# A new issue order on all five engines of a gated-delta attention and MoE kernel

## The diff under test

Every function, instruction, buffer and semaphore wait is kept; only the lists of calls are permuted, on SyncE, GpSimd, ScalarE, VectorE and TensorE. Of its parts:

- TensorE issues the projections of slot 3 (a_kv, a_g, a_q) ahead of the first inverse (i_Mt(0, ...), i_Y(0, ...)), not between its steps.
- late_consts, w_down_cut (ScalarE) and w_down_rest (GpSimd) stand later; zero_first stands behind the second a_rstd_pow; router_mm and score_mm stand later on TensorE.
- In the recurrence, b_rhs of the next chunk mostly stands ahead of b_o on TensorE and VectorE, b_qw often ahead of b_s, and b_p often ahead of b_state.
- VectorE's f_pick2(1) to f_pick2(3), count_others and TensorE's f_mm are spread between other steps; slot 7's first two chunks are issued inside the last inverse (3, 0).

```diff
@@ -336,8 +336,8 @@
...
-            x_load(2); x_load(3); x_load(4); x_load(5); l_out(0); l_in(0); t_out(0); t_in(0); x_load(6); l_out(1)
-            l_in(1); x_load(7); t_out(1); t_in(1); x_own(); l_out(2); l_in(2); t_out(2); t_in(2); l_out(3); l_in(3)
+            x_load(3); x_load(2); x_load(4); l_out(0); l_in(0); x_load(5); t_out(0); t_in(0); l_out(1); x_load(7)
+            x_load(6); l_in(1); t_out(1); t_in(1); x_own(); l_out(2); l_in(2); t_out(2); t_in(2); l_out(3); l_in(3)
...
@@ -484,15 +484,15 @@
...
-            a_rstd_pow(slot[0]); cut_projections(); zero_first(); a_rstd_pow(slot[1]); far_spread(); router_lo()
-            a_values(slot[0]); w_down_rest(); a_rstd_pow(slot[2]); a_qa(slot[0]); i_far(0, 0); a_score_x(slot[1])
...
-            a_values(slot[7]); i_far(3, 1); i_far(3, 0); i_U32(3, 1); i_U32(3, 0); c_rstd_pow(); h_lo(0); h_lo(1)
+            a_rstd_pow(slot[0]); cut_projections(); a_rstd_pow(slot[1]); zero_first(); far_spread(); router_lo()
+            a_values(slot[0]); a_rstd_pow(slot[2]); a_qa(slot[0]); i_U32(0, 0); a_rstd_pow(slot[3]); a_qa(slot[1])
...
+            i_U32(1, 0); i_far(1, 1); a_rstd_pow(slot[6]); w_down_rest(); a_qa(slot[4]); c_bias()
...
+            a_score_x(slot[7]); i_far(3, 1); i_far(3, 0); i_U32(3, 1); i_U32(3, 0); c_rstd_pow(); h_lo(0); h_lo(1)
...
@@ -693,39 +693,38 @@
...
-            a_xn(slot[0]); a_xnT(slot[0]); router_hi(); late_consts(); a_alpha(slot[0]); a_xn(slot[1])
-            a_kss(slot[0], 0); a_kss(slot[0], 1); a_kss(slot[0], 2); a_beta(slot[0]); a_kss(slot[0], 3); w_down_cut()
...
+            a_xn(slot[0]); a_xnT(slot[0]); a_alpha(slot[0]); a_xn(slot[1]); a_kss(slot[0], 0); a_kss(slot[0], 1)
+            a_kss(slot[0], 2); a_beta(slot[0]); a_kss(slot[0], 3); a_g(slot[0]); router_hi(); a_q(slot[0])
...
+            a_g(slot[3]); i_Mt(0, 1); late_consts(); a_q(slot[3]); a_inject(slot[3]); a_kT(slot[3]); a_xnT(slot[4])
+            a_xn(slot[5]); i_Xd(0, 0); i_T32(0, 0); a_alpha(slot[4]); w_down_cut(); i_X32(0, 0); i_Xd(0, 1)
...
@@ -1108,52 +1107,53 @@
...
-            a_kv(slot[2], 1); a_row(slot[2]); a_kv(slot[2], 2); a_kv(slot[2], 3); solve(0); a_betak(slot[2])
-            a_dcol(slot[2]); a_gamT(slot[2]); a_xnT_lo(slot[3]); a_U(slot[2]); i_X8(0); a_row(slot[3])
-            a_norm(slot[6]); a_kv(slot[3], 0); a_kv(slot[3], 1); i_Y(0, 0, 0); a_kv(slot[3], 2); a_kv(slot[3], 3)
...
-            b_p(slot[5], 1); b_o(slot[4], 2); b_rhs(slot[4], 3); b_o(slot[5], 1); b_rhs(slot[5], 2); b_p(slot[4], 3)
-            i_Y(3, 0, 0); b_state(slot[5], 2); b_p(slot[5], 2); b_o(slot[4], 3); f_pick2(0); b_o(slot[5], 2)
-            b_rhs(slot[5], 3); b_score(slot[4]); i_Y(3, 0, 1); f_pick2(1); f_pick2(2); b_p(slot[5], 3); i_Y(3, 0, 2)
-            i_Zc(3, 0); b_o(slot[5], 3); f_pick2(3); b_score(slot[5]); count_others(0, 1, OTHERS - TAIL)
-            b_state(slot[7], 0); b_p(slot[7], 0); b_state(slot[6], 0); b_o(slot[7], 0); b_rhs(slot[7], 1)
...
+            a_kv(slot[2], 2); a_kv(slot[2], 3); a_row(slot[2]); a_dcol(slot[2]); solve(0); a_betak(slot[2])
+            a_xnT_lo(slot[3]); a_norm(slot[5]); a_gamT(slot[2]); a_U(slot[2]); a_kv(slot[3], 0); score_consts()
+            a_kv(slot[3], 1); a_kv(slot[3], 2); a_kv(slot[3], 3); a_betak(slot[3]); i_X8(0); i_Y(0, 0, 0)
...
+            b_o(slot[4], 2); b_p(slot[4], 3); b_o(slot[5], 1); b_o(slot[4], 3); f_pick2(0); i_Y(3, 0, 0)
+            b_state(slot[5], 2); b_p(slot[5], 2); b_o(slot[5], 2); b_rhs(slot[5], 3); i_Y(3, 0, 1); f_pick2(1)
+            i_Y(3, 0, 2); b_p(slot[5], 3); i_Zc(3, 0); b_o(slot[5], 3); f_pick2(2); b_score(slot[5])
+            b_state(slot[7], 0); b_score(slot[4]); b_p(slot[7], 0); b_o(slot[7], 0); b_rhs(slot[7], 1)
+            count_others(0, 1, OTHERS - TAIL); b_state(slot[6], 0); b_p(slot[6], 0); b_p(slot[7], 1)
+            b_state(slot[7], 1); b_o(slot[6], 0); b_rhs(slot[6], 1); f_pick2(3); b_rhs(slot[7], 2); b_p(slot[6], 1)
...
@@ -1433,58 +1433,59 @@
...
-            a_D(slot[2]); a_kT(slot[2]); a_kk(slot[2]); a_T(slot[3]); a_alpha(slot[3]); i_Mt(0, 0); a_kv(slot[3], 0)
-            a_kv(slot[3], 1); i_Y(0, 0, 0); i_Mt(0, 1); a_kv(slot[3], 2); a_kv(slot[3], 3); i_Y(0, 0, 1)
-            a_g(slot[3]); a_q(slot[3]); i_Y(0, 1, 0); i_Y(0, 0, 2); a_D(slot[3]); a_kT(slot[3]); a_T(slot[4])
...
-            i_Y(3, 0, 2); f_mm(3, 1); b_o(slot[5], 3); i_T32(3, 0); b_score(slot[5]); b_w(slot[7], 0); i_X32(3, 0)
-            b_s(slot[7], 0); b_qw(slot[7], 0); i_Z64(3, 0); i_T64(3, 0); i_X64(3, 0); b_w(slot[6], 0)
-            b_s(slot[6], 0); b_qw(slot[6], 0); b_o(slot[7], 0); b_rhs(slot[7], 1); b_w(slot[7], 1); b_o(slot[6], 0)
...
+            a_D(slot[2]); a_T(slot[3]); a_kT(slot[2]); a_kk(slot[2]); a_alpha(slot[3]); a_kv(slot[3], 0)
+            a_kv(slot[3], 1); a_kv(slot[3], 2); a_kv(slot[3], 3); a_g(slot[3]); a_q(slot[3]); i_Mt(0, 0); i_Mt(0, 1)
+            i_Y(0, 0, 0); i_Y(0, 1, 0); i_Y(0, 0, 1); a_D(slot[3]); a_kT(slot[3]); i_Y(0, 0, 2); a_T(slot[4])
...
+            f_mm(3, 1); b_score(slot[5]); i_X64(3, 1); b_score(slot[4]); b_w(slot[7], 0); i_T32(3, 0)
+            b_qw(slot[7], 0); b_s(slot[7], 0); i_X32(3, 0); b_o(slot[7], 0); b_rhs(slot[7], 1); i_Z64(3, 0)
+            i_T64(3, 0); b_w(slot[7], 1); i_X64(3, 0); b_w(slot[6], 0); b_s(slot[7], 1); b_s(slot[6], 0)
+            b_qw(slot[6], 0); b_qw(slot[7], 1); b_o(slot[6], 0); b_rhs(slot[6], 1); b_w(slot[6], 1)
+            b_rhs(slot[7], 2); b_o(slot[7], 1); b_qw(slot[6], 1); b_s(slot[6], 1); b_w(slot[7], 2)
```

More of the change, by code:

```diff
@@ new lines, in _ @@
+            i_X32(0, 1); w_copy(slot[0], 0); i_Z64(0, 1); a_q(slot[4]); i_T64(0, 1); a_kT(slot[4]); i_X64(0, 1)
+            a_xnT(slot[5]); w_copy(slot[1], 0); a_kss(slot[4], 2); a_xn(slot[6]); a_beta(slot[4]); a_kss(slot[4], 3)
+            w_copy(slot[0], 1); a_alpha(slot[5]); i_Mt(1, 0); i_Mt(1, 1); a_inject(slot[4]); w_copy(slot[0], 2)
+            i_Xd(1, 0); i_T32(1, 0); w_copy(slot[1], 1); i_X32(1, 0); w_copy(slot[0], 3); i_Z64(1, 0); i_T64(1, 0)
+            i_X64(1, 0); a_kss(slot[5], 0); a_kss(slot[5], 1); a_kss(slot[5], 2); a_kss(slot[5], 3)
@@ new lines, in _ @@
+            w_copy(slot[2], 0); a_beta(slot[5]); a_g(slot[5]); a_q(slot[5]); a_inject(slot[5]); a_kT(slot[5])
+            w_copy(slot[1], 2); w_copy(slot[2], 1); a_xnT(slot[6]); a_xn(slot[7]); i_Xd(1, 1); i_T32(1, 1)
+            w_copy(slot[2], 2); w_copy(slot[1], 3); a_alpha(slot[6]); i_X32(1, 1); i_Z64(1, 1); i_T64(1, 1)
+            i_X64(1, 1); a_kss(slot[6], 0); a_kss(slot[6], 1); a_kss(slot[6], 2); a_kss(slot[6], 3); a_beta(slot[6])
+            w_copy(slot[3], 0); a_g(slot[6]); w_copy(slot[2], 3); a_q(slot[6]); a_kT(slot[6]); a_xnT(slot[7])
@@ new lines, in _ @@
+            i_Mt(2, 1); a_inject(slot[6]); a_alpha(slot[7]); i_Mt(2, 0); a_kss(slot[7], 0); a_kss(slot[7], 1)
+            w_copy(slot[3], 1); a_beta(slot[7]); a_kss(slot[7], 2); a_kss(slot[7], 3); a_q(slot[7]); a_g(slot[7])
+            a_inject(slot[7]); a_kT(slot[7]); i_Xd(2, 1); i_T32(2, 1); i_Xd(2, 0); i_T32(2, 0); i_X32(2, 1)
+            i_Z64(2, 1); i_X32(2, 0); i_Z64(2, 0); i_T64(2, 1); w_copy(slot[3], 2); c_xnT(); i_T64(2, 0)
+            i_X64(2, 0); w_copy(slot[4], 0); i_X64(2, 1); w_copy(slot[3], 3); c_soft(); c_sigh(0); c_sigh(1)
@@ new lines, in _ @@
+            h_hi(0); i_Mt(3, 1); w_copy(slot[4], 1); h_hi(1); w_copy(slot[5], 0); i_Mt(3, 0); w_copy(slot[4], 2)
+            i_T32(3, 1); w_copy(slot[5], 1); f_out(0, 0); f_out(0, 1); i_Xd(3, 1); i_X32(3, 1); w_copy(slot[4], 3)
+            f_out(1, 0); w_copy(slot[5], 2); f_out(1, 1); i_Z64(3, 1); w_copy(slot[5], 3); f_out(2, 0); f_out(2, 1)
+            i_Xd(3, 0); i_T64(3, 1); f_out(3, 0); i_X64(3, 1); f_out(3, 1); w_copy(slot[7], 0); i_T32(3, 0)
+            i_X32(3, 0); i_Z64(3, 0); i_T64(3, 0); w_copy(slot[7], 1); i_X64(3, 0); w_copy(slot[6], 0)
@@ L730, in _ @@
+            w_copy(slot[6], 1); w_copy(slot[7], 2); w_copy(slot[6], 2); w_copy(slot[7], 3); w_copy(slot[6], 3)
         @engines.vector
@@ L1120, in _ @@
[L1120 to L1124, removed]
@@ L1130, in _ @@
-            b_rhs(slot[2], 1); a_U(slot[5]); b_state(slot[1], 2); b_p(slot[1], 2); a_dcol(slot[5])
-            b_state(slot[2], 1); b_p(slot[2], 1); a_xnT_lo(slot[6]); b_o(slot[1], 2); b_rhs(slot[1], 3)
-            b_o(slot[2], 1); b_rhs(slot[2], 2); solve(2); a_row(slot[6]); b_p(slot[1], 3); b_state(slot[2], 2)
-            b_p(slot[2], 2); b_o(slot[1], 3); a_kv(slot[6], 0); a_kv(slot[6], 1); b_o(slot[2], 2); b_rhs(slot[2], 3)
-            a_kv(slot[6], 2); a_kv(slot[6], 3); b_score(slot[1]); i_X8(2); a_betak(slot[6]); b_state(slot[3], 0)
@@ L1140, in _ @@
-            b_rhs(slot[3], 2); solve(3); b_state(slot[3], 2); b_p(slot[3], 2); c_xn(); b_o(slot[3], 2)
-            b_rhs(slot[3], 3); b_state(slot[4], 0); b_p(slot[4], 0); c_logits(); i_X8(3); c_h(0); b_o(slot[4], 0)
-            b_rhs(slot[4], 1); c_first(); i_Y(3, 1, 0); b_state(slot[4], 1); c_h(1); i_Y(3, 1, 1); b_p(slot[3], 3)
```

(75 more changed lines are left out.)

124 lines of the change are left out of this document (22 added, 102 removed).

## The program it belongs to

```python
x = x + attn(layernorm(x)); x = x + moe(layernorm(x))
# attn: q, k, v = x@W + b; k normalised; alpha, beta, gate sigmoids; per step t:
trans = a_t * (I - b_t * kkT)
S = einsum('bij,bjk->bik', S, trans) + b_t * vkT
o = einsum('bc,bcd->bd', q_t, S) * g_t        # then y = o @ Wo + bo
# moe, all batches in one routing order, top 2 of 8 experts:
position_in_expert = cumsum(expert_mask, axis=0) - 1
expert_mask = expert_mask * (position_in_expert < capacity)
hidden = silu(xf @ w_gate.T)
y = sum over e of combine[:, e:e+1] * (hidden @ w_down[e].T)
```

## The kernel as it stood

| what | value |
|---|---|
| time, median of 3 | 279.67 us |
| profiled execution, slowest core (core 6) | span 277.5 us |
| spans of the eight cores | 269.1 to 277.5 us |
| PE busy | 227.8 us, 82% |
| DVE / ACT / POOL busy | 166.5 / 121.1 / 96.6 us |
| mean granted clock, core 6 | 0.806 |
| chain that ended last | PE 62%, DVE 16%, DMA 8%, SPq 6%, issue 5%, ACT 3% |

### One profiled run, no edit

How to read it: one execution, slowest core, us unless ns; L and a number is a source line. 1 busy time by engine, 2 the same in 40 slices (tenths; PEclk the granted TensorE clock), 3 DMA queues, 4 the chain that set the end, 5 groups by cost and what they waited for, 6 DMA issues and landing times.

```text
span 277.5 us, 4491 instructions; the slowest of 8 cores (269.1 to 277.5 us)
## 1 busy us (share of the span) xinstructions
PE 227.8 (82%) x1457; PEld 199.0 (72%) x1457; DVE 166.5 (60%) x506; ACT 121.1 (44%) x360; POOL 96.6 (35%) x144
## 2 busy tenths in 40 slices
PE   8256785826999999999879999999999992979930
PEld 3145563515988799999769998998999982968830
DVE  4744867574464547368363557535863789944665
ACT  1467556452578455476523565532454132221200
POOL 2755849530552433051003217300351089600000
PEclk9957588685999569999955999757999996556985
DMA  5762011103012211001020001120000000000001
GB/s 136 92 219 76 2 40 44 19 5 76 0 17 48 28 18 38 2 0 22 5 35 12 0 2 15 12 32 11 4 0 0 2 0 1 0 2 0 1 2 38
DMA packets 29576, 7.33 MB, mean 26 GB/s; under 512 B 22864, under 2 KB 29136, under 8 KB 29520
## 3 DMA queue, kind: packets, MB, share of 16 engines
q1 hardware_dynamic: 29552, 7.04, 12.9%
HBM read 6.11 MB, written 1.18 MB: 26 GB/s over the span
## 4 chain that ended last, share of the span: by engine, by line
PE 62%; DVE 16%; DMA 8%; SPq 6%; issue 5%; ACT 3%; DVEq 0%; ACTq 0%
PE psB L1172 24%; PE psI L1172 19%; PE psA L1172 8%; PE psK L1172 8%; DMA earlier<-in_earlier 3%; DMA block<-l_image 2%; DVE store L1075 2%; DVE store L780 1%; DVE product L833 1%; DMA l_image<-U 1%; SPq L308 1%; PE psI L1287 1%; DVE store L1077 1%; DVE store L1073 1%; DVE block_inv L836 1%
## 5 line engine op out<-in xcount | busy, mean ns | idle before, releaser
L1172 PE MATMUL psB<-pT,store 128*128 128x128 f32 x64 | 14.6, 317 | 8.1 <-DVE pT L884 8.1
L1172 PEld LDWEIGHTS psB<-pT,store 128*128 128x128 f32 x64 | 11.3, 221 | 9.2 <-DVE pT L884 8.5
L608 ACT ACTIVATE store<-store 128x128 f32<-128x128 f32 x32 | 9.8, 307 | 18.1 <-DVE store L772 17.8
L514 ACT ACTIVATE w_end<-psB,store 128x128 f32<-128x128 f32 x24 | 8.8, 367 | 18.2 <-PE psB L1172 17.8
L1172 PE MATMUL psI<-Xc,far 128*128 128x32 f32 x128 | 16.0, 269 | 0.0
L473 POOL TENSOR_TENSOR store<-own_space 128x1024 f32<-128x1024 f32 x4 | 9.4, 2349 | 18.9 <-ACT own_space L692 18.5
L1172 PE MATMUL psA<-wkvb_cut,xnT_cut 128*128 128x266 f32 (+1 forms) x48 | 12.3, 376 | 4.3 <-ACT alpha_first L600 3.6
L1172 PEld LDWEIGHTS psI<-Xc,far 128*128 128x128 f32 x128 | 15.6, 192 | 0.2
L400 POOL TENSOR_TENSOR far<-U,far_full 128x512 f32<-128x512 f32 x8 | 10.5, 1317 | 12.2 <-DVE U L820 6.6
L540 ACT ACTIVATE Xf<-Xc 32x128 f32<-32x128 f32 x32 | 9.8, 307 | 10.7 <-DVE Xc L864 10.1
L833 DVE SCALAR_TENSOR_TENSOR product<-block,block_inv 128x1 f32<-128x1 f32 (+6 forms) x28 | 6.4, 230 | 12.9 <-DMA block<-l_image 12.1
(11 more groups left out here) (237 smaller groups left out, 698.9 us busy)
## 6 DMA issues: line engine op xcount, KB each, us to landing
xin<-in_x_slots SPq DMA_DIRECT2D x9, 256.0 KB, 3.0
own_space<-in_w_down_T SPq DMA_DIRECT2D x2, 512.0 KB, 8.9
l_image<-U SPq DMA_DIRECT2D x16, 32.0 KB, 1.7
Z8c<-t_image SPq DMA_DIRECT2D x4, 128.0 KB, 2.4
Z8f<-t_image SPq DMA_DIRECT2D x16, 32.0 KB, 2.4
eye<-in_eye SPq DMA_DIRECT2D x1, 256.0 KB, 4.5
t_image<-in_zeros SPq DMA_DIRECT2D x2, 128.0 KB, 8.2
block<-l_image SPq DMA_DIRECT2D x16, 8.0 KB, 2.0
```

The source lines that it names most:

```text
L514: act.activation(w_end[m][:, :], psB0[m][:, P:2 * P], ACT.Copy, scale=gamT[r][:, c * P + P - 1:c * P + P]).then_inc(S.w_ready[m], 1)
L608: act.activation(ch(qaT[r], c), kvb[r][:, c, 0:P], ACT.Square, accum_out=kss[m][:, c:c + 1]).then_inc(S.kss_ready, 1)
L1172: return nc.tensor.matmul(o, lhsT, r, start=start, stop=stop)
```

## Expected

The prediction took the kernel as bound by TensorE through the middle of the span and by latency in its holes. Its terms summed as 279.7 - 5 - 3 + 1 - 2 = 270.7 us, range 263 to 279 us.

## Measured

Run time went down by 9.2%.

| | before | after |
|---|---|---|
| median, us | 280.35 | 254.71 |
| range, us | 279.11 to 281.09 | 253.27 to 268.86 |
| ratio | | 0.908 (0.901 to 0.915) |
| profiled slowest core, us | 277.5 (core 6) | 251.8 (core 0) |
| its TensorE busy / idle, us | 227.8 / 49.7 | 219.0 / 32.8 |

What follows compares the result with a forecast made beforehand.

Steps and rivals of the forecast that it cites:

- The wait for the first inverse: TensorE, 48 to 66 us: slot 3's projections ahead of the first inverse fill its wait for images, solve and transfers; 5 us gained.
- The gate and query products: Slot 3's gate and query projections, ahead of the first inverse: about 2 us beside 3.0 us of key/value matmuls.
- a remark at the tail: At the end, after idling 5.37 us for pT, TensorE runs 16 us at granted clock 0.50; no separate size.
- The start: Near the start: w_down's rest moved past slot 6's statistics, ScalarE's cut and late constants later; about 3 us returned.
- Beside w_down's rest VectorE is held: In its later place, w_down's rest lies beside work of the full stage; 1 us given back.
- The tail: At the end: picks spread, inverse filled with slot 7's recurrence, against f_pick2(3) inside the recurrence; 2 us net gained.
- The fear that a pick inside the last recurrence costs its length: f_pick2(3) inside the recurrence of slots 7 and 6 counts against the tail's gain; the slower case put 5 us per pick.
- The recurrence's right-hand side ahead of the output product: In the recurrence, the right-hand side goes ahead of the output product; named with the tail, no size of its own.
- The way to a slower kernel: Tail picks and counts stop VectorE, w_down's rest stalls the full stage, clock low: 283 us; chance 0.12 of slower by over 1%.

## Afterwards

### Why the prediction had the direction and not the size

The prediction said 270.7 us, 9 us less; the kernel took 254.71 us, 25.6 us less, below the stated range of 263 to 279 us. The main cause is that TensorE, which takes its instructions in order, waits less: its idle time on the profiled slowest cores went from 49.7 to 32.8 us. Its busy time for the same 1457 matmuls went from 227.8 to 219.0 us, at a mean granted clock of 0.850 after 0.806, and 16.9 + 8.8 = 25.7 us. The experiments show what removed the idle time; what raised the clock stays open.

Means over the eight cores of each profiled execution, in us; idle is the span less TensorE's busy time:

| kernel | span | busy | idle |
|---|---|---|---|
| before | 274.2 | 222.4 | 51.7 |
| before, with the new start alone | 275.4 | 228.4 | 47.0 |
| after | 244.8 | 212.1 | 32.8 |
| after, with the first inverse in its old place | 259.7 | 220.8 | 38.9 |
| after, with the old tail | 252.9 | 212.2 | 40.6 |
| after, with the output product first | 250.9 | 216.2 | 34.7 |

The idle time of the three parts, 4.7, 6.1 and 7.8 us, adds up to 18.6 of the 18.9 us that idle fell. Their busy time does not add up: the new start alone made it 6.0 us longer, the old first inverse 8.7 us longer, the old tail 0.1 us longer.

- **The wait for the first inverse, put at 5 us: near in size, and its hole was misread.** The prediction had TensorE idle from 48 to 66 us because the first inverse waited for images that in-order TensorE could not pass, and filled the hole with one slot's projections. In the kernel before, idle was 8.46 us in that window, and the wait for the images, which ends at 66.3 us, was 1.9 us. Another 5.0 us were two waits for VectorE, 2.7 and 2.3 us, whose old order had slot 2's decay column and slot 3's transposed input behind the first solve; the new order of VectorE moved them forward. In the new kernel 1.37 us of that window are idle. The gate and query products, put at about 2 us for the two, took 1.49 and 1.48 us there. With slot 3's projections and the first inverse alone put back into their old order, VectorE's early steps kept, the wait for the images was 5.44 us, idle 5.9 us more on the slowest core, and the kernel took 267.43 us, 13.3 us more by the ratios (0.955 against 0.908). So the filling is worth its idle time once VectorE comes early; no run prices VectorE's part alone.
- **The clock had no term, only a remark at the tail.** 8.8 us of 25.7 are shorter busy time. With the old first inverse in the new kernel, busy time on the slowest core is 7.2 us longer, at granted clock 0.55 to 0.70 from 66 to 100 us, where five of eight cores of the new kernel show 1.00 and three 0.70 to 0.85. The kernel before, with the same order there, shows 0.80 to 0.95, so these 7.2 us belong to the mix of new start and old inverse. How the order sets the clock is open. Filling the wait for the images with 3.20 us of matmuls on zeros left the stretch behind at 0.50 to 0.70, and the runs, 261.92 to 271.75 us, do not part from the 263.00 to 270.81 us without them. A wait of 1.7 us for VectorE, later on, was not filled in either and stays a rival. The Trainium skill, "TensorE: Matmul & The Clock Gate", section "What's actually happening", has the gate follow how busy the engine has been; by that rule these stretches, in which the profile has it busy 30 to 33 of 34 us, would be at full clock, and the measurement decides against it here.
- **The start, put at 3 us: undersized, and its source is broader.** With only the start changed the kernel took 277.57 us, 5.5 us less, with 3 to 8 us inside the interval. The constants, the w_down ops and the router's small steps had stood on three engines ahead of slot 0 and 1. How much of this is the three bulk calls alone stays open: with only them put back into the new kernel, runs lay from 254.28 to 265.23 us.
- **Beside w_down's rest VectorE is held, put at 1 us given back: it cost nothing visible here.** In its new place the 4.51 us op lies beside two waits of VectorE for TensorE, 4.01 and 2.35 us. But placed some steps off, with the new order only up to the first inverse, it stretched one 128x25 product to 4.20 us. A 128x4 add took 2.40 us beside it before and 0.17 us clear of it. Both held instructions end with the GpSimd op, at 30.61 and 30.58 us and at 93.33 and 93.27 us. The Trainium skill, "SBUF — State Buffer", section "SBUF: two separate sides", has a shared port pair that a GpSimd instruction, or a VectorE instruction of some kinds (one with two SBUF inputs among them), takes whole for its length, while the other waits; by that rule, the trace agrees.
- **The tail, put at 2 us net: wrong in the penalty, and by idle time the largest miss.** With the old order from the last inverse on, the kernel took 263.56 us, 8.1 us over the new one, all of it idle time (7.8 us by the table), and TensorE's wait for pT was back at 5.34 us. The fear that a pick inside the last recurrence costs its length failed. From 195 to 233 us the new kernel's longest TensorE wait is 0.6 us, and the pick itself takes 2.73 us there, where GpSimd has done its own, against 5.80 us for the one that made the hole. The slowest core before, and not every core, also waited 2.8 us for pT near 140 us, behind the third solve; no run puts that back alone.
- **The recurrence's right-hand side ahead of the output product, named but not priced: about 4 us by medians.** With the product put back first everywhere the kernel took 259.94 us. It has no interval, and it overlaps with the tail.
- **The way to a slower kernel, 283 us, did not come.** It was to come from picks that stop VectorE in the tail and from w_down's rest, and neither did. Another way to lose the gain showed: with the new order only up to the first inverse and the old behind it, the kernel took 281.36 us, 0.993 of the kernel before. VectorE waited 7.00 us for GpSimd, which had waited 20.78 us for statistics that the old order places first.

The parts (5.5, 13.3 and 8.1 us) add up to 26.9 us against 25.6 us. They were taken off different kernels, and the first holds a clock loss and the second a clock cost that the whole change does not have, so as times they agree by luck as much as by sense; the idle times are the sounder sum.

### What to carry to other kernels

Price a filled hole on an in-order TensorE at its idle time, wait by wait: ask for each which engine ends it, since here 5.0 of 8.46 us were waits for VectorE's order and 1.9 us the wait that was to be filled. Give the granted clock a term and a range of its own; in these kernels the same matmuls kept TensorE busy from 211 to 228 us by the mean over the cores. Change the order of all engines together, and to the end: the front of this one alone gave 0.993, the whole 0.908. Put long GpSimd ops where VectorE waits for TensorE anyway, and spread VectorE's long side work between steps of the chain in place of a block ahead of it.
